# The first expert layer begins with eight tiles listed from the first four batches, and VectorE makes every addition of the expert weights inside the last three batches

## The chip, the core and the metric

The kernel runs on one core of a Trainium2 chip: TensorE (matmuls and 128x128 transposes, called PE in the profile), VectorE (DVE), ScalarE (ACT), GpSimd (POOL) and SyncE (SP, which here only issues DMA transfers). Every engine runs its own program in order and waits on semaphores of the others. The metric is the time of one execution on the device in microseconds (us); lower is better. A measurement of this kernel can tell a change of about 0.5% (5 us) from none.

## The reference

The input x is 8 batches of 256 rows of 512 numbers, so 2048 rows. Two layers follow, each a mixer and a feed-forward with two experts for each row. The part that matters here is the first layer:

```python
# attention over a paged cache, per batch: q from x, a window of 256 keys, softmax, output projection
a = L0_cond(x)
xt = a.reshape(-1, 512)
logits = clip(xt @ gate_w.T, -50, 50)
top_w, top_idx = top_k(logits, 2)            # two of 8 experts for each row
rw = softmax(top_w)
# each expert e has the common matrix W plus its own 4096 sparse cells:
#   delta_e[row, col] += (softmax(expert_atom_weights) @ atoms * sigmoid(importance))[e, cell]
out = xt @ W.T + sum_k rw[k] * (xt @ delta[top_idx[k]].T)
x = x + out
```

The second layer is a linear map with low-rank adapters, then eight experts of two matrices each with the two best experts for each row.

## The kernel before

**Attention.** The work runs in eight periods, one for each batch B. In each period VectorE takes the row maxima of 16 score blocks (`tops`), scales probabilities (`scale`), rotates the next queries (`rope_q`), copies finished rows and routes the batch before (`choose`, `place0`). The order inside a period is written out by hand and is the same for all engines. Between these steps stand five openings, `between(B, 0)` to `between(B, 4)`: the first ahead of the first maximum, the second after two of them, the third after eight, the fourth after ten, the fifth after fourteen. TensorE's projection of the second half of the queries of the next batch but one is named `p1`; SyncE may reload the one query buffer (`load_q`, L358) only after it.

**Expert weights.** For each expert the kernel builds W plus its sparse cells. GpSimd scatters the cells into a table in DRAM (`m_buf`, finished when `mscat` is full). The table comes back in 16 pieces m of 512 KB through two staging buffers (`stage[m % 2]`, fetched by SyncE at L398); VectorE adds W to each piece in two additions of 128x512 (L1686, 32 additions in all) and signals `m_done`. Before the change the additions stand one at each opening of batches 5 and 6, two at each opening of batch 7, and twelve after the batches. The last five pieces have buffers of their own (`tail`, L435), which are free only after the last scores.

**Routing and the expert loop.** `place0` counts how many rows each expert has; GpSimd scatters each row twice into a buffer `rows` sorted by expert (`send`, L633). `tiles(0)` turns the counts into a list of 39 tiles of 128 rows (`ex_i` the expert, `row_i` the first row): 24 full ones (signalled with `r_ok`) and 15 that may be partly filled (`q_ok`). `layer0` then does for each tile: SyncE fetches 128 rows (L441), TensorE transposes them (L736), ScalarE copies the result (L1254), TensorE multiplies by the expert's matrix (four matmuls of 128x512, L730), VectorE scales by the routing weight into `y_sb[t % 2]` (L2037), and GpSimd adds the rows into one of two sums in DRAM (L704, `accumulate`, even tiles into one and odd tiles into the other; VectorE may overwrite `y_sb[s]` only when the addition has landed). Four row buffers let SyncE run two pairs of tiles ahead. The second layer already starts its experts from a list of eight tiles (`early`, L1791), made while its last batches are still being routed.

Before the change the first tile waits for the list of full tiles, for all sixteen pieces and, through SyncE (`xs_sc`), for the rows of all batches:

```python
pe.wait_ge(S["r_ok"], 1)
pe.wait_ge(S["m_done"], 16)
```

## Time and profile before

| what | value |
|---|---|
| runs shown | 1009.72, 1011.19 and 1015.0 us (median 1011.19) |
| profiled execution, first to last instruction | 1013.1 us, 18703 instructions |
| TensorE busy | 953.2 us (94%) |
| VectorE busy | 562.0 us (55%) |
| ScalarE busy | 398.9 us (39%) |
| GpSimd busy | 360.9 us (36%) |

The profiled execution has no separate timing besides its span of 1013.1 us, which lies inside the range of the three runs and 1.9 us above their median.

How the rows below are read. A row of a timeline is: start in us from the beginning of the span, length in us, engine, line of the kernel, operation, what it writes and reads, how many instructions are merged (x), and in brackets how long the engine stood idle ahead of it and what ended that. R is one of the four large SBUF regions and ps is PSUM. SPq is SyncE's DMA queue; the length of its rows is the time of issuing. A row of stretches gives the stretch, its length, and then for PE, weight loads, DVE, ACT and POOL the busy time with the number of instructions, then the share of full clock granted to TensorE, the DMA share and GB/s. Small gaps between dependent VectorE instructions count as not busy in it.

### The profile page before, as it was taken

The page shows a single profiled execution, that of the slowest core. Times are in us where ns is not written, and L with a number is a line of the kernel's source. Part 1 is how long each engine was busy: PE and PEld are TensorE (multiplying, and loading weights), DVE is VectorE, ACT ScalarE, POOL GpSimd, SP SyncE. Part 2 cuts the span into 40 slices and gives each one's busy share as a digit, 9 for nine tenths or more (in the row PEclk, how much of TensorE's full clock was granted, in tenths as well). Part 3 has the DMA queues.
Part 4 walks back from the last instruction along what each step waited for, and adds up shares of the span by engine and source line. Part 5 has one row for each costly group of instructions (what it writes and reads, how often), then busy time and mean ns, then how long its engine had stood idle before and what let it go on. Part 6 is the DMA issues. An engine that isn't in the chain of part 4 may idle for free.

```text
span 1013.1 us, 18703 instructions
## 1 busy us (share of the span) xinstructions
PE 953.2 (94%) x4754; PEld 620.4 (61%) x4755; DVE 562.0 (55%) x2431; ACT 398.9 (39%) x1256; POOL 360.9 (36%) x475
## 2 busy tenths in 40 slices
PE   8998999997988989879999999999999999999997
PEld 3457565554555555534444447888767767767764
DVE  5777758887558789763433442556733333333332
ACT  3643366656555576201111111222524344334332
POOL 3576015666772351113343340333312221211212
PEclk9995699999898999979999999999999999999999
DMA  7864923345236355447898746994745445545431
GB/s 259 262 249 120 343 63 85 94 141 131 56 58 203 128 166 173 147 168 198 196 213 200 183 102 216 351 387 168 222 99 119 102 95 114 115 85 112 100 70 38
DMA packets 82065, 160.35 MB, mean 158 GB/s; under 512 B 17479, under 2 KB 22743, under 8 KB 80464
## 3 DMA queue, kind: packets, MB, share of 16 engines
q1 hardware_dynamic: 45712, 95.39, 28.9%
q0 software_dynamic: 24832, 42.71, 20.5%
q10 hardware_dynamic: 11456, 21.51, 6.5%
q8 instruction: 24, 0.39, 0.2%
q14 instruction: 41, 0.34, 0.1%
HBM read 102.17 MB, written 69.00 MB: 169 GB/s over the span
## 4 chain that ended last, share of the span: by engine, by line
PE 68%; issue 12%; DVE 11%; DMA 4%; DVEq 2%; SPq 1%; ACT 1%; POOL 1%; ACTq 1%; POOLq 0%
PE ps L730 55%; PE ps L736 4%; PE ps L785 2%; DVE R L1662 2%; DVE R L1686 2%; PE ps L792 1%; PE ps L804 1%; PE ps L742 1%; DMA R<-m_buf 1%; DVE R L1651 1%; DMA R<-rows 1%; DMA R<-in_x_t 1%; PE ps L1018 1%; PE ps L827 1%; PE ps L1020 1%
## 5 line engine op out<-in xcount | busy, mean ns | idle before, releaser
L730 PE MATMUL ps<-R 128*128 128x128 f32 (+4 forms) x2768 | 680.1, 401 | 6.4 <-ACT R L1324 1.4
L730 PEld LDWEIGHTS ps<-R 128*128 128x128 f32 x2768 | 416.3, 192 | 219.5 <-issue 202.4
L704 POOL DMA_INDIRECT out_x<-R,tok_i x39 | 60.6, 1554 | 228.0 <-DVEq L2126 138.3
L1324 ACT ACTIVATE R<-ps,inv_f 128x128 f32<-128x128 f32 x156 | 44.5, 368 | 174.8 <-PE ps L730 159.3
L633 POOL DMA_INDIRECT rows<-R,slot_i x64 | 63.8, 997 | 132.8 <-ACT lg L1288 62.8
L704 POOL DMA_INDIRECT acc<-R,tok_i x39 | 60.6, 1555 | 113.4 <-DVE R L2037 110.3
L736 PE MATMUL ps<-ident,R 128*128 128x128 f32 x440 | 66.5, 282 | 20.1 <-issue 7.2
L1146 ACT ACTIVATE R<-R,nmx 128x384 f32<-128x384 f32 x128 | 78.0, 614 | 17.4 <-DVE nmx L1651 13.4
L736 PEld LDWEIGHTS ps<-ident,R 128*128 128x128 f32 x440 | 53.4, 145 | 48.1 <-issue 33.2
L1651 DVE CUSTOM_DVE_ANT_0 R<-ps,R,q_scale 128x384 f32<-128x384 f32 x128 | 76.1, 614 | 9.2 <-issue 9.2
L1316 ACT ACTIVATE R<-R 128x2048 f32 x39 | 74.6, 1913 | 2.1 <-issue 2.0
L2121 DVE TENSOR_TENSOR R<-ps,R 128x512 f32<-128x512 f32 x39 | 27.0, 691 | 87.1 <-PE ps L730 87.1
L785 PE MATMUL ps<-R 64*128 64x384 f32 x256 | 58.7, 553 | 14.0 <-issue 9.2
L1152 ACT ACTIVATE R<-ps 128x384 f32<-128x384 f32 x128 | 55.8, 489 | 34.7 <-PE ps L792 32.8
L641 POOL DMA_INDIRECT m_buf<-tot,cell_i x32 | 53.0, 1657 | 27.9 <-DMA m_buf<-tot,cell_i 22.7
L792 PEld LDWEIGHTS ps<-ident,R 128*128 128x128 f32 x384 | 43.7, 144 | 24.7 <-issue 15.9
L792 PE MATMUL ps<-ident,R 128*128 128x128 f32 x384 | 56.2, 284 | 1.3 <-DVE R L1662 1.1
L1254 ACT ACTIVATE R<-ps 128x512 f32<-128x512 f32 x39 | 23.2, 597 | 83.2 <-PE ps L736 67.7
L1662 DVE TENSOR_SCALAR R<-R,rsum 128x384 f32<-128x384 f32 x128 | 49.8, 431 | 5.0
L2002 DVE COPY meta<-R 128x4 f32<-128x4 f32 x78 | 12.4, 209 | 71.6 <-DMA R<-rows 67.2
L804 PE MATMUL ps<-R 128*64 128x256 f32 x384 | 50.9, 402 | 0.9 <-ACT R L1123 0.8
L785 PEld LDWEIGHTS ps<-R 64*128 64x128 f32 x256 | 25.8, 200 | 36.8 <-issue 21.4
(330 smaller groups left out, 976.9 us busy)
## 6 DMA issues: line engine op xcount, KB each, us to landing
R<-rows SPq DMA_DIRECT2D x78, 258.0 KB, 5.3
R<-in_b SPq DMA_DIRECT2D x39, 256.0 KB
m_buf<-R SPq DMA_DIRECT2D x8, 1024.0 KB, 13.8
R<-m_buf SPq DMA_DIRECT2D x16, 512.0 KB, 4.3
R<-in_fc ACTq DMA_DIRECT2D x16, 512.0 KB
R<-acc SPq DMA_DIRECT2D x32, 256.0 KB
R<-in_fc ACTq DMA_DIRECT2D x8, 1024.0 KB
R<-in_x_t SPq DMA_DIRECT2D x4, 1024.0 KB, 9.0
```

The costliest lines, as they stand in the source:

```text
L633: po.indirect_dma_start(out=rows_d, out_offset=bass.IndirectOffsetOnAxis(ap=slot_i[:, c, t:t + 1], axis=0), in_=rows[:, t, :], in_offset=N ...
L704: po.indirect_dma_start(out=sums[s], out_offset=bass.IndirectOffsetOnAxis(ap=tok_i[:, s:s + 1], axis=0), in_=rows[s], in_offset=None, boun ...
L730: m = pe.matmul(out, lhs(k), rhs(k), start=(k == 0 and first), stop=(k == KC - 1 and last))
L736: m = pe.transpose(out[:, k * P:(k + 1) * P], src[:, k * P:(k + 1) * P], ident[:])
L785: pe.matmul(ps[:, 2 + u % 4, 0:KW], q_t[s][base:base + 64, jj, qt * P:(qt + 1) * P], k_t[s][base:base + 64, p, qt * P:qt * P + KW], start= ...
L792: m = pe.transpose(ps[:, 6 + u % 2, c * P:(c + 1) * P], prob[u % 4][:, c * P:(c + 1) * P], ident[:])
L804: n = pe.matmul(ps[HD * x:HD * (x + 1), 1, KC // 2 * P * (m % 2):KC // 2 * P * (m % 2 + 1)].rearrange("p (i q) -> p i q", q=P), kv[s][:, q ...
L1146: ac.activation(prob[u % 4], msk_s[u % 4], ACT.Exp, bias=nmx[:, u:u + 1], scale=-1.0, accum_out=sums[:, u:u + 1]).then_inc(S["s_exp"], 1)
L1152: ac.activation(prob_t[u // 4 % 2][:, u % 4].rearrange(flat), ps[:, 6 + u % 2, 0:KW], ACT.Copy).then_inc(S["s_pe"], 1)
L1316: ac.activation(fc1_s[s], fc1[:, :, e, :], ACT.Copy).then_inc(S2["k_w"][s], 1)
L1651: ve.tensor_tensor_reduce(out=msk_s[u % 4], in0=ps[:, 2 + u % 4, 0:KW], in1=mask[:, u // NH, :], scale=q_scale[:, B % 2, u:u + 1], scalar= ...
L1662: TS(prob[u % 4], prob[u % 4], rsum[:, u % NH:u % NH + 1], None, ALU.mult).then_inc(S["s_sc"], 1)
```

## The change

A table `ADDS` says how many of the 32 additions stand at each opening of batches 5, 6 and 7: 6, 10 and 16. The buffers `tail` go away, so all 16 pieces pass through the two staging buffers, and `m_done` becomes a pair, one for each buffer. SyncE's fetches move: in batches 4 and 5 behind `load_q`, in batch 6 all of pieces 4 to 7 behind it, and pieces 8 to 15 behind batch 6's four copies into the sums. `early`, in three parts, is made for the first layer too, from the counts of batches 0 to 3, in batch 5 (last opening) and batch 6 (third and fourth opening). TensorE starts on these eight tiles right after its last attention work; the last routing (`last_routing`) is cut in nine steps that VectorE takes one after each of the first nine tiles' scaling, and GpSimd's last scatter comes between the accumulations of tile 0 and tile 1. The clearing of the ends of the sorted buffer (`zero_ends`) moves behind these.

```diff
+ADDS = {5: (0, 2, 1, 2, 1), 6: (2, 2, 2, 2, 2), 7: (3, 3, 3, 3, 4)}
...
+        def add_piece(tensor_tensor, m, q):
+            k, x, e = KC - 1 - m // 4, P * (m % 4), slice(4 * q, 4 * q + 4)
+            return tensor_tensor(m_w[:, k, e, x:x + P], stage[m % 2].rearrange("p (r e) -> p e r", e=NE)[:, e],
+                                 w0_t[:, k, x:x + P].unsqueeze(1).broadcast_to([P, 4, P]), ALU.add)
...
-            fetch_of = {4: (0, 1), 5: (2, 3), 6: (4, 5, 6), 7: (7, 8, 9, 10)}
+            def next_m(*pieces):
+                for m in pieces:
+                    wait(sp, S2["m_done"][m % 2], m // 2)
+                    fetch_m(m)
             for b in range(NB):
                 if b == 4:
                     sp.wait_ge(S["mscat"], 16 * ST)
-                for m in fetch_of.get(b, ())[0:1 if b == 5 else 9]:
-                    wait(sp, S["m_done"], m - 1)
-                    fetch_m(m)
                 if b + 2 < NB:
                     sp.wait_ge(S["bk"], uses(b)["p1"] + 1)
                     load_q(b + 2)
-                for m in fetch_of.get(b, ())[1:] if b == 5 else ():
-                    sp.wait_ge(S["m_done"], m - 1)
-                    fetch_m(m)
-                sp.wait_ge(S["s_pv"], 4 * b + 2)
+                if b == 4:
+                    next_m(0, 1)
+                if b == 5:
+                    next_m(2, 3)
+                if b == 6:
+                    next_m(4, 5, 6, 7)
+                if b < NB - 1:
+                    sp.wait_ge(S["s_pv"], 4 * b + 2)
                 for c in (b, b + 1) if b == 6 else (b,) if b < 6 else ():
                     sp.dma_start(a0[c], x0[c]).then_inc(S["acc_z"], 16)
                     sp.dma_start(a1[c], zero[:, 0:T // P * D]).then_inc(S["acc_z"], 16)
                 if b in (1, 2):
                     e = 4 * (b - 1)
                     sp.dma_start(xs_end[:, e:e + 4, :], zero[:, 0:DX].unsqueeze(1).broadcast_to([P, 4, DX])).then_inc(S["zdone"], 16)
-            sp.wait_ge(S["s_dot"], 16 * NB)
-            for m in range(11, 16):
...
+            next_m(8, 9)
+            sp.wait_ge(S["r_early"], 1)
             for t in (0, 2):
                 rows = rows_of(t)
-                sp.wait_ge(S["xs_sc"], 32 * NT)
+                sp.wait_ge(S["xs_e"], 64 * SEEN)
                 for s in BOTH:
                     fetch(rows[s], t + s, S4["l_in"][t + s])
-            zero_ends(sp, 1, range(NE // 2))
-            with sp.Fori(0, FP // 2 - 1) as h:
+            next_m(*range(10, 16))
+            for i in range(EARLY // 2 - 2):
+                rows0(i, 2 * (i % 2))
+            sp.wait_ge(S["r_ok"], 1)
+            sp.wait_ge(S["xs_sc"], 64 * (NB - SEEN))
+            with sp.Fori(EARLY // 4 - 1, FP // 2 - 1) as h:
                 rows0(2 * h, 0)
                 rows0(2 * h + 1, 2)
+            zero_ends(sp, 1, range(NE // 2))
...
+            def last_rows(b):
...
-            accumulate((d["acc0"], d["acc1"]), y_sb, S2["l_ye"], S2["l_st"])
+            sums = (d["acc0"], d["acc1"]), y_sb, S2["l_ye"], S2["l_st"]
+            last_rows(NB - 2)
+            accumulate(*sums, range(1))
+            last_rows(NB - 1)
+            accumulate(*sums, range(1, NTILE))
...
-            pe.wait_ge(S["s_ot"], 2 * NB)
-            half("h1", 2).then_inc(S["e_in"], 1)
-            half("a1", 3).then_inc(S["e_in"], 1)
-            idle(2, 7)
-            count(at, NB)
-            idle(15, 7)
-            pe.wait_ge(S["r_ok"], 1)
-            pe.wait_ge(S["m_done"], 16)
...
+                    if isinstance(i, int) and i == 0 and s == 0:
+                        count(at, NB, 6)
+            pe.wait_ge(bc, at["rt"])
+            turn_x0(0, 0, 0, 0)
+            pe.wait_ge(S["s_ot"], 2 * NB)
+            half("h1", 4).then_inc(S["e_in"], 1)
+            turn_x0(0, 0, 0, 1)
+            half("a1", 5).then_inc(S["e_in"], 1)
+            pe.wait_ge(S["r_early"], 1)
+            for x in range(2):
+                pe.wait_ge(S2["m_done"][x], 8)
+            layer0(0, 0, BOTH, BOTH)
+            layer0(0, 1, BOTH, BOTH)
+            with pe.Fori(1, EARLY // 4) as h:
+                layer0(h, 0, BOTH, BOTH)
+                layer0(h, 1, BOTH, BOTH)
+            pe.wait_ge(S["r_ok"], 1)
...
-                if i == 1:
+                if i == EARLY // 2:
...
+            adds, begun = add_cells(), early()
 
             def between(B, n):
                 if B == 0 and n < 4 or B in (1, 2) and n in (1, 3):
                     next(index)
-                if B in (5, 6):
-                    next(adds, None)
-                if B == 7:
-                    next(adds, None)
-                    next(adds, None)
+                for _ in range(ADDS[B][n] if B in ADDS else 0):
+                    next(adds)
+                if B == 5 and n == 4:
+                    ve.wait_ge(S["mscat"], 16 * ST)
+                    next(begun)
+                if B == 6 and n in (2, 3):
+                    next(begun)
...
-            for _ in range(2):
-                next(adds, None)
             row_high(at, "h2", NT - 2, 0)
-            for _ in range(3):
-                next(adds, None)
             ve.wait_ge(S["e_in"], 1)
-            TS(lg[:, 1, :], ps[:, 2, D // 2:DG - D // 2], 50.0, -50.0, ALU.min, ALU.max).then_inc(S["e_lg"], 1)
+            TS(lg[:, 1, :], ps[:, 4, D // 2:DG - D // 2], 50.0, -50.0, ALU.min, ALU.max).then_inc(S["e_lg"], 1)
             for _ in choose(0):
                 pass
-            for _ in place0(at, NT - 2):
-                pass
-            ends()
-            for _ in tiles(0):
-                pass
-            for _ in adds:
-                pass
-            ve.wait_ge(S["xs_sc"], 32 * NT)
+            ve.wait_ge(S["xs_e"], 64 * SEEN)
+            def last_routing():
+                for _ in place0(at, NT - 2, 6):
+                    pass
+                yield
+                ends()
+                yield from tiles(0)
...
+                    next(iter(between), None)
                 ve.drain()
             meta0(0, 0, BOTH)
+            listed = last_routing()
+            for i in range(EARLY // 2 + 2):
+                layer0(i // 2, i % 2, BOTH, BOTH, listed)
             mark(x2_rows, 0, NT)
-            with ve.Fori(0, PAIRS // 2 - 1) as h:
+            for _ in listed:
+                pass
+            with ve.Fori(EARLY // 4 + 1, PAIRS // 2 - 1) as h:
```

SyncE's transfers around batches 4 to 7. L358 and L364 load queries, L398, L404 and L435 fetch pieces of the table, L427/L428 and L439/L440 set up the sums. Before:

```order
L398 DMA R<-m_buf 128x1024 [waits mscat]
L398 DMA R<-m_buf 128x1024
L358 DMA R<-in_x_t 128x4x256 [waits bk]
L427 DMA acc<-in_x 16x8192 [waits s_pv]
L428 DMA acc<-R 128x1024
L398 DMA R<-m_buf 128x1024 [waits m_done]
L358 DMA R<-in_x_t 128x4x256 [waits bk]
L398 DMA R<-m_buf 128x1024 [waits m_done]
L427 DMA acc<-in_x 16x8192 [waits s_pv]
L428 DMA acc<-R 128x1024
L398 DMA R<-m_buf 128x1024 [waits m_done] x3
```

Now:

```order
L364 DMA R<-in_x_t 128x4x256 [waits bk,mscat]
L404 DMA R<-m_buf 128x1024 x2
L439 DMA acc<-in_x 16x8192 [waits s_pv]
L440 DMA acc<-R 128x1024
L364 DMA R<-in_x_t 128x4x256 [waits bk]
L404 DMA R<-m_buf 128x1024 [waits m_done_0]
L404 DMA R<-m_buf 128x1024 [waits m_done_1]
L439 DMA acc<-in_x 16x8192 [waits s_pv]
L440 DMA acc<-R 128x1024
L404 DMA R<-m_buf 128x1024 [waits m_done_0]
L404 DMA R<-m_buf 128x1024 [waits m_done_1]
```

The fetches of pieces 0, 1 and 2 moved from ahead of a load of queries to behind it; the load in batch 5, and now piece 2, waits for `p1` through `bk`.

TensorE from the last projection (L730, 128x264, waits `bc,s_ot`) to its first expert tile; L804 is the last sum over values, L742 matmuls that only keep the engine busy, L845 the count of rows. Before:

```order
L804 MATMUL ps<-R 64x256 [waits s_pe]
L804 MATMUL ps<-R 64x256 x5
L730 MATMUL ps<-R 128x264 [waits s_ot]
L730 MATMUL ps<-R 128x264 x3
L730 MATMUL ps<-R 128x256 x4
L742 MATMUL ps<-ident 128x512 x2
L845 MATMUL ps<-selb,tri 128x16 [waits bc,r_sel]
L846 MATMUL ps<-selb,ones 128x16
L742 MATMUL ps<-ident 128x512 x15
L736 MATMUL ps<-ident,R 128x128 [waits l_in_0,m_done,r_ok]
```

Now:

```order
L822 MATMUL ps<-R 64x256 [waits s_pe]
L822 MATMUL ps<-R 64x256 x5
L754 MATMUL ps<-ident,R 128x128 [waits l_in_0,bc]
L754 MATMUL ps<-ident,R 128x128 x3
L748 MATMUL ps<-R 128x264 [waits s_ot]
L748 MATMUL ps<-R 128x264 x3
L754 MATMUL ps<-ident,R 128x128 [waits l_in_1]
L754 MATMUL ps<-ident,R 128x128 x3
L748 MATMUL ps<-R 128x256 x4
L974 TENSOR_LOAD ex_i [waits m_done_1,m_done_0,r_early]
L748 ISA [waits l_xt_0]
L748 MATMUL ps<-R 128x512
```

The transposes of tiles 0 and 1 stand between the last projections, the filler matmuls are gone, and the first tile waits for `r_early` in place of `r_ok`; the count follows tile 0.

## Rows read from the trace of the kernel before

**Rows 1.** The page: span; issues of row fetches (count, size, us to landing).
```profile
span 1013.1 us, 18703 instructions
R<-rows SPq DMA_DIRECT2D x78, 258.0 KB, 5.3
```

**Rows 2.** Stretches: batch 4 (no additions), batch 6, batch 7.
```profile
258.60:295.54 36.94, 36.16 (x194) 22.39 (x195) 27.38 (x128) 23.59 (x89) 28.09 (x33) 0.95 0.29 60
343.20:381.76 38.56, 35.90 (x204) 22.49 (x201) 32.26 (x136) 23.75 (x89) 15.62 (x26) 0.98 0.42 136
381.76:415.30 33.54, 29.14 (x173) 19.14 (x172) 31.10 (x131) 19.80 (x55) 4.03 (x5) 1.00 0.49 156
```

**Rows 3.** Timeline of TensorE from the last attention work to the expert loop.
```profile
417.47 1.52 PE L804 MATMUL ps<-R 128*64 128x256 f32 x12
419.75 3.77 PE L730 MATMUL ps<-R 128*128 128x264 f32 x16 [0.76 <-issue]
...
455.56 3.60 PE L730 MATMUL ps<-R 128*128 x8
...
487.82 3.70 PE L730 MATMUL ps<-R 128*128 x8
```

**Rows 4.** Timeline of VectorE: additions at batches 5, 6, 7 and after.
```profile
305.50 1.07 DVE L1686 TENSOR_TENSOR R<-R 128x512 f32<-128x512 f32 x1 [7.84 <-DMA R<-m_buf]
...
323.87 1.08 DVE L1686 TENSOR_TENSOR R<-R 128x512 f32<-128x512 f32 x1
...
343.20 1.08 DVE L1686 TENSOR_TENSOR R<-R 128x512 f32<-128x512 f32 x1
...
381.76 2.08 DVE L1686 TENSOR_TENSOR R<-R 128x512 f32<-128x512 f32 x2
...
415.30 2.07 DVE L1686 TENSOR_TENSOR R<-R 128x512 f32<-128x512 f32 x2
...
440.36 6.95 DVE L1686 TENSOR_TENSOR R<-R 128x512 f32<-128x512 f32 x7
```

**Rows 5.** Stretches: last `place0`; then its four sends beside `tiles(0)`.
```profile
427.28:429.15 1.87, 1.87 (x5) 0.82 (x5) 1.41 (x11) 0.00 (x0) 0.00 (x0) 1.00 0.00 0
429.32:434.35 5.03, 5.03 (x13) 2.25 (x12) 3.90 (x21) 0.00 (x0) 3.98 (x5) 1.00 0.41 158
```

**Rows 6.** Timeline of GpSimd: accumulations of tiles 3 and 5.
```profile
472.24 1.54 POOL L704 DMA_INDIRECT acc<-R,tok_i  x1 [6.03 <-DVE R L2037]
...
480.36 1.54 POOL L704 DMA_INDIRECT acc<-R,tok_i  x1 [2.77 <-DVE R L2037]
```

**Rows 7.** Timeline of VectorE in the same loop (tiles 5 and 6).
```profile
478.71 0.15 DVE L2035 CAST tok_i<-tok_f 128x1 int32<-128x1 f32 x1 [3.51 <-DMA acc<-R,tok_i]
...
482.09 0.74 DVE L2037 TENSOR_SCALAR R<-ps,w_row 128x512 f32<-128x512 f32 x1
```

**Rows 8.** Timeline of SyncE's issues, batches 4 to 6.
```profile
300.32 0.83 SPq L398 DMA_DIRECT2D R<-m_buf  x2
301.19 0.49 SPq L358 DMA_DIRECT2D R<-in_x_t  x1
...
326.72 0.38 SPq L358 DMA_DIRECT2D R<-in_x_t  x1
327.15 0.51 SPq L398 DMA_DIRECT2D R<-m_buf  x1
...
374.02 0.52 SPq L427 DMA_DIRECT2D acc<-in_x  x1
```

**Rows 9.** Line L398: landing of the eleven pieces fetched there.
```profile
DMA to landing us min/median/max: 3.8/4.3/5.2
```

**Rows 10.** Stretches: `early` in layer two (two parts), transfers after batch 6.
```profile
682.89:685.40 2.51, 2.51 (x15) 2.13 (x13) 1.88 (x14) 0.77 (x3) 0.00 (x0) 1.00 0.94 354
693.37:695.65 2.28, 2.28 (x13) 1.94 (x12) 1.71 (x11) 0.57 (x3) 0.00 (x0) 1.00 0.41 159
374.00:382.00 8.00, 5.50 (x42) 3.69 (x42) 4.91 (x28) 4.30 (x11) 3.91 (x4) 1.00 0.90 314
```

More of the change, by code:

```diff
@@ L134, in program @@
         stage = [words(R2, 10752 + 1024 * s, [1024]) for s in range(2)]
-        tail = [words(R2, 1024 * n, [1024]) for n in range(5)]
         w_o = words(R4, 0, [KC, DG])
@@ L693, in _, with accumulate @@
                         send(a_rows, t, c, S["xs_sc"])
-            def accumulate(sums, rows, made, stored):
-                for t in range(NTILE):
+            def accumulate(sums, rows, made, stored, tiles=range(NTILE)):
+                for t in tiles:
                     s = t % 2
@@ L838, in cell_sums, with count @@
                 m.then_inc(bk, 1)
-            def count(at, n):
+            def count(at, n, b=0):
                 wait(pe, S["r_sel"], n)
@@ L972, in layer0 @@
                         turn_x0(i + 1, h + odd, 2 - 2 * odd, s)
-            for s in range(2):
-                turn_x0(0, 0, 0, s)
-            with pe.Fori(0, FP // 2) as h:
+                    if isinstance(i, int) and i == 0 and s == 0:
[15 more added lines that the diff above has]
+            pe.wait_ge(S["r_ok"], 1)
+            with pe.Fori(EARLY // 4, FP // 2) as h:
                 layer0(h, 0, BOTH, BOTH)
@@ L1250, in layer0 @@
             def layer0(i, slots=BOTH):
-                for s in slots:
+                for s in slots if not isinstance(i, int) or i > 0 else ():
                     ac.wait_ge(S2["l_tx"][s], i + 1)
@@ L1258, in _ @@
                 layer0(i)
+                if i == 0:
+                    for x in range(2):
+                        ac.wait_ge(S2["m_done"][x], 8)
                 if i < 4 * KC:
                     load_fc(fc1, fc1_v, i, 4, S["fc1_d"])
-                if i == 1:
+                if i == EARLY // 2:
                     zero_ends(ac, 1, range(NE // 2, NE))
@@ L1761, in place, with place0 @@
                 yield
[L1763 removed]
+            def place0(at, t, b=0):
                 wait(ve, bk, at["rt"] + 1)
                 ve.memset(junk[:, 3:4], 0.0)
[L1766 removed]
+                return place(a_rows, t, 0, ps[:, b, 0:2 * NE], ps[:, b, 2 * NE:4 * NE], (bc, 1))
             def ends():
@@ L2016, in tokens, with layer0 @@
                 ve.scalar_tensor_tensor(tok_f[:], tok_f[:], -1.0, meta[:, :, 0], ALU.add, ALU.add)
-            def layer0(h, odd, slots, after):
+            def layer0(h, odd, slots, after, between=()):
                 i = 2 * h + odd
@@ L2093, in _ @@
             begun = early()
+            next(begun)
             linear(SEEN + 1, False, True, begun)
@@ L2134, in _ @@
             ve.wait_ge(S["x2_e"], 64 * SEEN)
-            next(late)
+            while not next(late):
+                pass
             layer1(0, BOTH, BOTH)
-            next(late)
+            for _ in late:
+                pass
             with ve.Fori(1, PAIRS - 2) as i:
```

89 lines of the change are left out of this document (36 added, 53 removed).

## The prediction, written before the run

> **What bounds the kernel now.** I read the page first for the span [rows 1], then the table of stretches, to see which engine is full in each batch [rows 2], and then the timelines around the places that the change touches. Three things are to be seen. First, in the attention batches TensorE and VectorE are both close to full: batch 4, which has no additions, takes 36.94 us with TensorE busy 36.16; batch 6 with five additions takes 38.56, and VectorE's busy time there is 32.26 where it was 27.38. So five additions cost a batch next to nothing, since they fill time that VectorE had left; what is left after them is the question. Second, between the last attention work on TensorE (the last sum over values, 417.47 + 1.52 = 418.99) and the matmul of expert tile 1 (455.56) lie 36.6 us [rows 3], in which VectorE makes its last twelve additions, the last seven of them from 440.36 to 447.31 [rows 4]; tile 0's transposes follow these. Third, the expert loop is even: tiles 1 to 9 start 4.03 us apart (487.82 - 455.56, over 8), of which the matmul is 3.60 [rows 3].
>
> **The change part by part.** I use the clock of the run before and ask what each part adds or takes away.
>
> *The start of the expert loop: -27.1.* TensorE's new order after 418.99 is: transposes of tile 0 (0.43, the difference of 4.03 and 3.60), which fit in its wait until 419.75 for ScalarE's copy of the last heads; the last two projections, 3.77 us together [rows 3], with tile 1's transposes between them (0.43); reading the two expert numbers (0.26, my estimate from the gap between pace and work). Tile 0's matmul then starts at 419.75 + 3.77 + 0.43 + 0.26 = 424.2, tile 1's at 428.2, plus 0.2 for the count: 428.4. Before it was 455.56. What covers this: the rows of tiles 0 to 3 are fetched before batch 7, and the last addition lies at batch 7's last opening, 10 us ahead of the end.
>
> *The ninth tile: +3.5.* With T as the end of tile 0's matmul, tile 8's transposes are wanted after the matmul of tile 6, at T + 6 x 4.03 = T + 24.2. Its row number comes from `last_routing`. VectorE scales tile 0 (0.74), runs `place0` (1.87 [rows 5]) and GpSimd sends the last batch's rows, four sends that fill some 5 us (3.98 busy in the stretch of 5.03 [rows 5]): until about T + 8. Only then comes the accumulation of tile 1, and its landing is what VectorE needs before it may scale tile 3: 478.71 - 472.24 = 6.5 after its start [rows 6, 7], so T + 14.5. From an odd tile to the next even one VectorE took 482.09 - 478.71 = 3.4 [rows 7]; with a step of the routing between (5.03 in four steps, 1.3 each) tile 4 is scaled at T + 19.9, and the step after it gives `r_ok` at T + 21.5. SyncE reads two row numbers (1 to 1.5 us, an estimate from the length of its programs) and the rows land 5.3 after the issue [rows 1]: T + 28.2. TensorE waits 4.0. The loop of odd accumulations went round in 8.1 us (480.36 - 472.24 [rows 6]) where two matmuls with transposes need 2 x 3.9, so a little is won back afterwards; I take 3.5, with 0 and 8 as bounds (0 if SyncE and the landing are 4 us quicker; 8 if the sends delay one more round).
>
> *Batch 5: +7.8.* The fourth opening now holds the second half of piece 1 and the first half of piece 2. Piece 2 is fetched behind the load of queries, which waits for the projection `p1`. The same place in the run before: load at 326.72, next piece at 327.15 [rows 8]; pieces landed 3.8 to 5.2 after issue, 4.3 in the median [rows 9]: 331.4. VectorE comes to the opening at 323.87 [rows 4], as before, since it has made three additions by then in both versions; one addition takes it to 324.9, and it waits 6.5 us (5.9 to 7.5). Behind the wait on VectorE stand the maxima of blocks 10 and 11, and for these wait ScalarE's exponentials and TensorE's last score blocks, so the whole second half of the batch moves. One more addition at 6.95 / 7 = 1.0 [rows 4] and the first part of `early` (0.25, a tenth of the first part in [rows 10]) make 7.8.
>
> First the row, then the rule: the pieces of 512 KB landed in 3.8 us at best [rows 9]. The Trainium skill (DMA: Bandwidth & Descriptors, Anatomy of one DMA) fits a transfer as about 2.0 us plus bytes over 436 GB/s, an estimate of 3.2 us for such a piece. By that the waits for pieces would shrink by about 1 us each and the sum below would be near -1; the trace does not agree, its fastest piece being slower, and the sum goes by the rows.
>
> *The head of batch 5: 0.* Before, the first addition stood at the first opening and waited 7.84 us for piece 0, until 305.50 [rows 4]. Now two maxima go first, but the fetch at 300.32 stands behind the load of queries that came second at 301.19 [rows 8], another 512 KB, so that piece 0 lands 1 to 2.5 us later. Both halves of piece 0 then follow at once. The stall moves by one opening and hardly changes: between -1.5 and +1.5.
>
> *Batch 6: +8.5.* Five more additions (5.2) and the rest of `early` (2.51 - 0.25 + 2.28 = 4.5 [rows 10]) are 9.7 us of VectorE. Not busy are 38.56 - 32.26 = 6.3 us [rows 2], but `early` itself, a block that waits for nothing, is busy for 1.88 of 2.51 [rows 10]: a good part of "not busy" is the gap between dependent instructions. I take 1.2 us as truly free; the bounds are 3.4 (all 6.3 free) and 9.7 (none). Pieces 4 to 7 come in time: each is fetched at least an opening ahead.
>
> *Batch 7: +8.7.* Six more additions are 6.2 (2.08 for two [rows 4]); 33.54 - 31.10 = 2.4 are not busy [rows 2], which I take as gaps; bounds 3.8 and 6.2. Then the two staging buffers. Piece 8 is wanted at the first opening, 381.76 [rows 4], and is now fetched behind the four copies into the sums, issued from 374.02 [rows 8]; the queues moved 314 GB/s in the 8 us after 374 [rows 10], 2.5 MB, of which the copies are 2.1: piece 8 is through at 382 and landed at 383, a wait of 1.2. Piece 10 can be fetched when piece 8 is used up, stands behind four row fetches, and is wanted about 4 us later: 1.0. Piece 13 has about 4 us too: 0.3. The others have 6 or more. Together 2.5; bounds 0 and 6.
>
> *At nothing.* The twelve additions that leave the tail are in the -27.1. `zero_ends` moves behind tile 9 on ScalarE and behind the full tiles on SyncE: SyncE runs two pairs (16 us) ahead of TensorE with a landing of 5.3, which hides it; without that cover it would cost about 2 us. The second layer runs the same instructions as before.
>
> Sum: -27.1 + 3.5 + 7.8 + 0 + 8.5 + 8.7 = +1.4. Against the profiled span of 1013.1 that is 1014.5; the span lies 1.9 above the median of the runs shown, so I put it on the median of 1011.2: **1012.6 us**. Nearly everything won at the start of the expert loop is spent before it.
>
> **Rivals.**
> - *VectorE has room (chance 0.22).* If all that is not busy in batches 6 and 7 takes additions, batch 6 costs 3.4 and batch 7 3.8 + 2.5, and the sum is -27.1 + 3.5 + 7.8 + 3.4 + 6.3 = -6.1: 1005. For it: five additions were free in batch 6 against batch 4. Against it: the share of gaps in `early` is a quarter, and a quarter of 38.56 is more than the 6.3.
> - *The ninth tile comes a round late (chance 0.30), on the other side.* If the four sends hold up the accumulation of tile 1 further, or the rows of tile 8 land slowly beside ScalarE's weight loads, TensorE waits 8 to 10 rather than 4: +6 to +8, 1017 to 1019. It decides when `r_ok` comes later than T + 17.4 (24.2 less 5.3 and 1.5); each us after that is one of waiting, and my T + 21.5 is already past it. Against it: the row fetches of the other tiles landed in 5.3 in the median.
> - *The change does not do what it says (0.05).* If the first tile still waited for something of the last batch, such as its rows, the 27.1 would be gone and 25 added: about 1037. Against it: the order shows no such wait.
>
> **How the numbers follow.** My case has 0.43 and by itself the range 1008 to 1017. The others lie outside on both sides, so the range that holds 8 in 10 is 1005 to 1020.5. 0.5% (5 us) is about what a measurement of this kernel tells from no change: faster than 1006.1 is the first rival, 0.22; slower than 1016.3 is most of the second, the third, and the edge of mine, 0.32; 0.46 remain.
>
> **What the profile after would show.** Tile 1's matmul about 8 us after the last sum over values, where 36 lay; in batch 5 VectorE standing 6 to 7 us ahead of one addition, released by the transfer from `m_buf`; batch 6 some 47 us and batch 7 some 42 us long; TensorE standing about 4 us ahead of the transposes of tile 8. I am wrong if batches 6 and 7 lengthen by less than half of this, if piece 2 is there when VectorE wants it, or if the ninth tile waits much more or not at all.

## The result and the profile after

The changed kernel takes 1027.0 us in the median (1022.5 to 1030.5), the kernel before 1010.5 beside it: 1.0147 times as long (the ratio is taken from the single runs and is not the quotient of the two medians), with a 95% interval of 1.0098 to 1.0196. The prediction was 1012.6 us with a range up to 1020.5, so it was wrong: the loss is about 15 us where 1.4 was forecast. The profiled execution has a span of 1028.2 us, 15.1 more than the one before [rows 1].

TensorE counts the routed rows once for each batch (`count`, two small matmuls), and up to the end of batch 7 in the same place of the program in both kernels, so the stretches from count to count show where the time went. The rows are those of batch 5, batch 6, batch 7 and of the expert loop (from the matmul of tile 1 to the first matmul of the linear layer); the columns are the bounds, the length, then busy time and instructions of PE, PEld, DVE, ACT and POOL, the granted clock, the DMA share and GB/s. First the kernel before:

```profile
294.11:337.97 43.86, 36.08 (x196) 22.69 (x195) 31.51 (x132) 23.98 (x88) 21.26 (x39) 0.92 0.53 164
337.97:376.38 38.41, 35.90 (x196) 22.29 (x195) 32.38 (x136) 23.64 (x88) 14.81 (x26) 0.96 0.40 128
376.38:411.78 35.40, 28.71 (x172) 18.44 (x171) 31.38 (x130) 20.63 (x57) 5.37 (x6) 1.00 0.48 165
455.56:613.35 157.79, 156.60 (x468) 75.37 (x467) 60.71 (x264) 26.00 (x57) 60.63 (x39) 1.00 0.76 180
```

The same four stretches of the changed kernel:

```profile
294.37:349.59 55.22, 41.15 (x196) 24.54 (x195) 33.33 (x135) 23.87 (x88) 21.88 (x39) 0.85 0.45 145
349.59:396.45 46.86, 39.71 (x196) 24.18 (x195) 41.12 (x166) 24.09 (x88) 15.49 (x25) 0.93 0.36 116
396.45:443.55 47.10, 34.09 (x173) 21.90 (x171) 36.73 (x134) 20.81 (x57) 4.44 (x5) 0.82 0.49 169
459.49:628.31 168.82, 159.45 (x470) 76.75 (x467) 71.16 (x327) 25.89 (x57) 64.48 (x43) 0.98 0.77 184
```

Batch 5 grew by 11.4 us, batch 6 by 8.5, batch 7 by 11.7 and the expert loop by 11.0; from the count that ends batch 7 to the matmul of tile 1 (411.78 to 455.56 before, 443.55 to 459.49 now) 27.8 were won. With 0.3 ahead of batch 5 and 0.1 behind the loop that is the 15.1. One thing shows only in TensorE's busy time and in its granted clock: TensorE runs the same 196 instructions of batch 5 in 41.15 us of busy time where it took 36.08, at a granted clock of 0.85 for 0.92, and those of batch 7 in 34.09 for 28.71, at 0.82 for 1.00. So of the 11.4 us of batch 5 TensorE stood 6.3 (14.1 for 7.8) and took 5.1 more for the same work, and of the 11.7 of batch 7 it stood 6.3 and took 5.4 more: a stretch in which TensorE has to stand can cost a second time, by the slower clock behind it.

Three waits of VectorE for a piece stand in the attention batches, where the kernel before had one of 7.84 us [rows 4]. The timeline of VectorE (start, length, operation, and in brackets the idle time ahead of it and what ended that):

```profile
307.96 2.06 DVE L327 TENSOR_TENSOR R<-R 128x512 f32<-128x512 f32 x2 [7.99 <-DMA R<-m_buf]
...
334.77 1.07 DVE L327 TENSOR_TENSOR R<-R 128x512 f32<-128x512 f32 x1 [7.58 <-DMA R<-m_buf]
...
406.44 2.06 DVE L327 TENSOR_TENSOR R<-R 128x512 f32<-128x512 f32 x2 [6.41 <-DMA R<-m_buf]
```

They are pieces 0, 2 and 8. SyncE's issues show what each stood behind: the load of queries (L364) ahead of pieces 0 and 1 and again ahead of 2 and 3, and the four copies into the sums (L439, L440) ahead of 8 and 9; the old order stands in [rows 8]:

```profile
300.31 0.38 SPq L364 DMA_DIRECT2D R<-in_x_t  x1
300.73 1.05 SPq L404 DMA_DIRECT2D R<-m_buf  x2
...
329.31 0.38 SPq L364 DMA_DIRECT2D R<-in_x_t  x1
329.74 0.98 SPq L404 DMA_DIRECT2D R<-m_buf  x2
...
394.09 0.52 SPq L439 DMA_DIRECT2D acc<-in_x  x1
...
396.93 1.21 SPq L404 DMA_DIRECT2D R<-m_buf  x2
```

The timeline of TensorE at the head of the loop has the two stalls, ahead of the transposes of tile 8 and of the matmul of tile 10; the matmul behind each is slow (4.61 and 5.39 us where the others take 3.60):

```profile
459.49 3.68 PE L748 MATMUL ps<-R 128*128 x8
...
485.30 1.12 PE L754 MATMUL ps<-ident,R 128*128 128x128 f32 x4 [2.76 <-DMA R<-rows]
486.20 4.61 PE L748 MATMUL ps<-R 128*128 x8
...
501.31 5.39 PE L748 MATMUL ps<-R 128*128 x8 [2.32 <-ACT R L1282]
```

Tile 10's stall was not forecast: ScalarE issues its four zeroing transfers in one go, 4.64 us, ahead of the copy (L1282) that this matmul needs:

```profile
495.84 4.64 ACTq L335 DMA_DIRECT2D rows<-zrow  x4
500.58 0.60 ACT L1282 ACTIVATE R<-ps 128x512 f32<-128x512 f32 x1 [6.46 <-issue]
```

### The profile page after: what moved, and what is told of

The parts are those of the page before. It is cut to its first block, busy times and chain, and to the rows that moved or that the text cites. A ratio compares the mean times of both kernels' runs of the same rounds, so it can differ in the third digit from the quotient of the medians.

```text
span 1028.2 us, 18622 instructions
## 1 busy us (share of the span) xinstructions
PE 954.2 (93%) x4720; PEld 624.6 (61%) x4721; DVE 564.8 (55%) x2456; ACT 399.4 (39%) x1256; POOL 359.8 (35%) x475
## 4 chain that ended last, share of the span: by engine, by line
PE 56%; DMA 18%; DVE 11%; issue 6%; POOL 4%; DVEq 3%; SPq 1%; ACT 1%; ACTq 1%; POOLq 0%
PE ps L748 47%; DMA acc<-R,tok_i 8%; DMA m_buf<-tot,cell_i 5%; PE ps L754 3%; DMA R<-m_buf 3%; DVE R L327 2%; PE ps L803 2%; POOL m_buf L654 1%; PE ps L822 1%; PE ps L810 1%; DVE R L1693 1%; DMA R<-rows 1%; DMA R<-in_x_t 1%; DVE R L1682 1%; PE ps L1042 1%
## 5 line engine op out<-in xcount | busy, mean ns | idle before, releaser
L803 PE MATMUL ps<-R 64*128 64x384 f32 x256 | 62.7, 565 | 25.5 <-DVE nmx L1682 18.8
L754 PE MATMUL ps<-ident,R 128*128 128x128 f32 x440 | 66.7, 281 | 15.8 <-DVE nmx L1682 8.2
L810 PE MATMUL ps<-ident,R 128*128 128x128 f32 x384 | 58.3, 291 | 1.2 <-DVE R L1693 1.1
L1282 ACT ACTIVATE R<-ps 128x512 f32<-128x512 f32 x37 | 22.0, 597 | 71.9 <-PE ps L754 62.2
## 6 DMA issues: line engine op xcount, KB each, us to landing
m_buf<-R SPq DMA_DIRECT2D x8, 1024.0 KB, 11.7
```

The costliest lines, as they stand in the source:

```text
L754: m = pe.transpose(out[:, k * P:(k + 1) * P], src[:, k * P:(k + 1) * P], ident[:])
L803: pe.matmul(ps[:, 2 + u % 4, 0:KW], q_t[s][base:base + 64, jj, qt * P:(qt + 1) * P], k_t[s][base:base + 64, p, qt * P:qt * P + KW], start= ...
L810: m = pe.transpose(ps[:, 6 + u % 2, c * P:(c + 1) * P], prob[u % 4][:, c * P:(c + 1) * P], ident[:])
```

## The experiments

Lengths in us, each from one profile; times relative to runs of the kernel before on the same chip.

| kernel | median us | ratio (95%) | batch 5 | batch 6 | batch 7 | end of batch 7 to tile 1 | loop |
|---|---|---|---|---|---|---|---|
| before | 1010.5 | 1 | 43.9 | 38.4 | 35.4 | 43.8 | 157.8 |
| changed | 1027.0 | 1.0147 (1.0098 to 1.0196) | 55.2 | 46.9 | 47.1 | 15.9 | 168.8 |
| 1 pieces ahead of queries | 1015.1 | 1.0013 (0.9988 to 1.0037) | 47.8 | 46.9 | 47.3 | 15.9 | 164.9 |
| 2 pieces 8, 9 ahead of copies | 1020.5 | 1.0073 (1.0043 to 1.0104) | 60.5 | 45.0 | 45.3 | 15.9 | 164.4 |
| 3 head of the loop | 1025.3 | 1.0125 (1.0089 to 1.0161) | 57.4 | 45.0 | 46.9 | 16.0 | 165.1 |
| 4 all three | 1014.7 | 0.9997 (0.9973 to 1.0021) | 49.0 | 45.2 | 45.2 | 15.9 | 164.8 |
| 5 weights behind the loop | 1029.0 | 1.0171 (1.0135 to 1.0206) | 61.0 | 45.0 | 46.8 | 16.0 | 159.1 |
| 6 before, zeroing late | 1012.6 | 1.0015 (0.9984 to 1.0047) | 47.8 | 35.2 | 34.1 | 42.9 | 156.6 |
| 7 small additions | 1003.6 | 0.9923 (0.9893 to 0.9953) | 52.1 | 38.4 | 39.1 | 16.0 | 164.4 |
| 8 all, and three more | 1011.7 | 1.0012 (0.9984 to 1.0039) | 50.3 | 45.7 | 42.7 | 16.0 | 163.8 |
| 9 queries ahead of the scatter | 1000.9 | 0.9889 (0.9853 to 0.9925) | 40.0 | 46.4 | 41.3 | 15.9 | 163.7 |
| 10 GpSimd shares | 997.7 | 0.9853 (0.9833 to 0.9874) | 41.0 | 46.7 | 39.0 | 16.2 | 163.4 |
| 11 half the weights behind | 1005.6 | 0.9934 (0.9913 to 0.9954) | 40.3 | 47.6 | 43.9 | 15.9 | 154.4 |

A stage differs between profiles of the same code: batch 5 of the changed kernel takes 55.2, 57.4, 60.5 and 61.0 (kernels 2, 3 and 5 have the same batch 5), batches 5 and 6 of the kernel before 43.9 and 47.8, 38.4 and 35.2 (kernel 6 has the same attention). A difference of one stage under some 3 us, in batch 5 under 5, tells nothing by itself.

### 1. Pieces ahead of the loads of queries

```diff
+                if b == 4:
+                    next_m(0, 1)
+                if b == 5:
+                    next_m(2)
                 if b + 2 < NB:
                     sp.wait_ge(S["bk"], uses(b)["p1"] + 1)
                     load_q(b + 2)
-                if b == 4:
-                    next_m(0, 1)
                 if b == 5:
-                    next_m(2, 3)
+                    next_m(3)
```

> Pieces 0, 1 and 2 are fetched ahead of the loads of queries, as the kernel before did; the rest is the changed kernel. Theory L (late pieces): what the change lost before the expert loop is mostly VectorE standing still for pieces that come late (7.99, 7.58 and 6.41 us in the profile, against 7.84 before). Then the wait for piece 2 goes and that for piece 0 falls to 5 or 6 us, and the time falls by 8 to 10 us, from 1027 to 1017 to 1019. Rival V (VectorE is full): the additions themselves, at 1.0 us each, make the batches longer, and a wait that goes is filled by work that waits elsewhere: the time falls by 0 to 3 us.

Theory L held, and by more than the 8 to 10 us that it forecast: 1.0013, some 13 us less than the changed kernel. The wait for piece 2 is gone (VectorE's opening at 323.48 takes two additions without idle time), that for piece 0 fell only from 7.99 to 7.21:

```profile
306.64 2.06 DVE L327 TENSOR_TENSOR R<-R 128x512 f32<-128x512 f32 x2 [7.21 <-DMA R<-m_buf]
...
323.48 2.08 DVE L327 TENSOR_TENSOR R<-R 128x512 f32<-128x512 f32 x2
```

Batch 5 is 7.4 us shorter than in the changed kernel's profile, and 10 to 13 shorter than in the three others: a wait of some 7.6 cost its length or more.

### 2. Pieces 8 and 9 ahead of the copies

```diff
                 if b == 6:
-                    next_m(4, 5, 6, 7)
+                    next_m(4, 5, 6, 7, 8, 9)
...
-            next_m(8, 9)
             sp.wait_ge(S["r_early"], 1)
```

> Pieces 8 and 9 are fetched ahead of the four copies into the sums, as soon as their buffers are free; the rest is the changed kernel. Theory L: the wait of 6.41 us at the first opening of batch 7 goes and the time falls by 5 to 6.5 us, to about 1021. Rival M (the wait moves): the copies then stand in the way of pieces 10 to 12, or the addition of piece 12 waits for the copies, and the time falls by 0 to 2 us.

In the profile rival M is right: piece 8 is there, and the wait stands four additions later, 5.51 us for 6.41.

```profile
411.14 2.05 DVE L327 TENSOR_TENSOR R<-R 128x512 f32<-128x512 f32 x2 [5.51 <-DMA R<-m_buf]
```

Batch 7 fell by 1.9 us, which is within the scatter. The time fell by 0.7%, but the intervals overlap, and no stage of this profile answers to so much; that stays open.

### 3. The head of the loop

```diff
-                if i == EARLY // 2:
-                    zero_ends(ac, 1, range(NE // 2, NE))
+                if NE // 2 <= i < NE:
+                    zero_ends(ac, 1, [i])
...
-                    next(iter(between), None)
+                    for _ in range(3 if between != () and i == 1 and s == 0 else 1):
+                        next(iter(between), None)
```

> ScalarE's four zeroing transfers are spread over the pairs 4 to 7 instead of standing together at pair 4, and the three routing steps that end in r_ok are made together after the scaling of tile 2; the rest is the changed kernel. Theory S (two stalls of TensorE at the head of the loop, 2.76 us ahead of the transposes of tile 8 and 2.32 ahead of the matmul of tile 10, each with a slow matmul behind it, 1.0 and 1.8 us more): both go, and the time falls by 6 to 8 us, to 1019 to 1021. Rival O (the round of the odd accumulations sets the pace of the whole loop): the tiles start earlier and wait later for the sums, and the time falls by 0 to 3 us.

Rival O held: 1.0125 for 1.0147, with intervals that overlap. Both stalls are gone, and TensorE now waits for VectorE's scaled tiles (`y_sb`, L2052) once in nearly every pair:

```profile
496.55 3.69 PE L748 MATMUL ps<-R 128*128 x8 [0.82 <-DVE R L2052]
...
505.37 3.70 PE L748 MATMUL ps<-R 128*128 x8 [0.82 <-DVE R L2052]
...
514.31 3.27 PE L748 MATMUL ps<-R 128*128 x7 [0.93 <-DVE R L2052]
```

The loop takes 165.1 us, as long as in kernels 1, 2 and 7 (164.4 to 164.9), which keep both stalls. The loss has only moved. In kernels 1, 2 and 7 the matmul of tile 12 starts 49.6 to 51.1 us after that of tile 1, where the kernel before has 44.3, and the next twelve tiles take 46.5 to 47.4 (47.0 before); here tile 12 starts at 44.0, and the next twelve take 53.1. That the accumulations would have taken in those kernels what the stalls took is argued and not shown, since this kernel changes two things at once. The 168.8 of the changed kernel's own profile is the longest of four with that loop.

### 4. All three

> All the edits of the three kernels beside it together. If theories L and S hold, the gains add up: 19 to 24 us less than the changed kernel, 1003 to 1008, faster than the kernel before by 0.3 to 0.7%. If the additions fill VectorE (V) and the accumulations set the pace of the loop (O): at most 6 us less, 1021 or more.

It has the edits of 1 to 3. The gains did not add up: 0.9997, between the two forecasts and no more than the first edit alone within the intervals. VectorE waits 6.85 us for piece 0 and 5.39 in batch 7, and the loop keeps its 165.

### 5. The weights of layer two behind the loop

```diff
-                if i < 4 * KC:
-                    load_fc(fc1, fc1_v, i, 4, S["fc1_d"])
...
             layer0(PAIRS - 1, LAST)
+            for i in range(4 * KC):
+                load_fc(fc1, fc1_v, i, 4, S["fc1_d"])
```

> The changed kernel with the sixteen loads of layer two's expert weights (512 KB each, 8 MB) issued after the last tile of the expert loop instead of one for each of the first sixteen pairs. In the runs so far the loop takes 164 to 169 us from the matmul of tile 1 to the end of its idle matmuls, with and without the two stalls at its head, where the kernel before took 157.8. Theory D (the transfers of the loop set its pace: the DMA engines are busy for 0.85 to 0.93 of the stretch, and the change moved 2 MB of zeroing and sends of rows into it, so that an accumulation lands in 7.3 us instead of 6.3): without the 8 MB an accumulation lands in 6 us or less, the loop falls to 150 to 156 us, TensorE's own pace, and the time falls by 8 to 12 us if the loads are still in time for layer two. Rival O (the round of the odd accumulations is set by the engines' hand-overs alone): the loop stays at 164 to 168.

The time did not fall (the loads are late for layer two, which takes 12 us more), but the loop is on theory D's side: 159.1 us, less than O's 164 to 168 and more than the 150 to 156 that D forecast. The landing of the accumulations in 80 us of the loop (484 to 564), minimum, median and maximum, in the changed kernel and then in this one:

```profile
L718 POOL DMA_INDIRECT acc<-R,tok_i x18: 1542/1550/1551, 483.6 to 560.3; - x18
...
DMA to landing us min/median/max: 4.9/6.2/9.0
```

```profile
L718 POOL DMA_INDIRECT acc<-R,tok_i x20: 1542/1550/1552, 488.3 to 562.9; - x20
...
DMA to landing us min/median/max: 4.7/4.9/6.7
```

With 8 MB less beside them they land in 4.9 for 6.2, and 20 start in the window where 18 did.

### 6. The kernel before with the late zeroing alone

```diff
-            zero_ends(sp, 1, range(NE // 2))
             with sp.Fori(0, FP // 2 - 1) as h:
                 rows0(2 * h, 0)
                 rows0(2 * h + 1, 2)
+            zero_ends(sp, 1, range(NE // 2))
...
-                if i == 1:
+                if i == 4:
                     zero_ends(ac, 1, range(NE // 2, NE))
```

> The kernel before with one part of the change alone: the eight zeroing transfers of layer one (258 KB each) are made inside the expert loop, SyncE's four behind the full tiles and ScalarE's four at pair 4, instead of ahead of the loop and at pair 1. Theory D: 1 MB more moves inside the loop at 200 GB/s, so the loop grows by 3 to 5 us and the kernel by 0.3 to 0.5%, beside a stall of TensorE of up to 4 us at pair 5. Rival O: only the stall at pair 5 shows, and it is won back by the end: no change beyond 2 us.

Rival O is right in the profile. From the matmul of tile 1 on the loop takes 156.6 us, where the kernel before has 157.8, and the stretch ahead of it 42.9 for 43.8; D's 3 to 5 us did not come. The time is unchanged, though its interval does not shut out D's 0.3%.

```profile
447.51:604.10 156.59, 154.62 (x469) 75.11 (x467) 61.04 (x264) 26.01 (x57) 60.63 (x39) 1.00 0.79 188
```

In the 80 us that begin 25 us after the matmul of tile 1 the core moved 222 GB/s, and 199 in the kernel before, so more went beside the accumulations and the loop kept its length. It is one profile, of one of the quickest of ten executions (1004.0 us; the median is 1012.6).

### 7. Additions of 16 columns

```diff
-            return tensor_tensor(m_w[:, k, e, x:x + P], stage[m % 2].rearrange("p (r e) -> p e r", e=NE)[:, e],
-                                 w0_t[:, k, x:x + P].unsqueeze(1).broadcast_to([P, 4, P]), ALU.add)
+            return tensor_tensor(m_w[:, k, e, x:x + 16], stage[m % 2].rearrange("p (r e) -> p e r", e=NE)[:, e, 0:16],
+                                 w0_t[:, k, x:x + 16].unsqueeze(1).broadcast_to([P, 4, 16]), ALU.add)
```

> The changed kernel with every addition cut to 16 of its 128 columns, so that seven eighths of the expert weights are never formed; the fetches and all waits for pieces stay. Theory V' (VectorE is full, an addition in batches 6 and 7 costs its own length of 1.0 us): from one count of the routing to the next, batch 6 falls from 46.9 to 38 to 40 us and batch 7 from 47.1 to 39 to 41; batch 5 falls by 2 to 3 us from 55.2 since its two waits for pieces stay. The time falls by 16 to 20 us. If VectorE has room: batches 6 and 7 fall by 3 us or less each.

V' held, with 0.9923 by some 23 us instead of the 16 to 20 forecast. The kernel leaves seven eighths of the expert weights unformed. Batches 6 and 7:

```profile
344.82:383.22 38.40, 35.47 (x196) 21.67 (x195) 32.41 (x164) 23.67 (x88) 13.55 (x25) 1.00 0.42 135
383.22:422.36 39.14, 31.30 (x172) 20.19 (x171) 24.30 (x136) 20.52 (x57) 4.42 (x5) 0.91 0.59 210
```

Ten additions of 1.04 us in batch 6 became ten of 0.22, 8.2 us less, and the batch fell by 8.5, to the length of before. TensorE's clock is 1.00 again and its busy time 35.47. Batch 7 fell by 8.0 with its waits for pieces still in it.

### 8. All edits, and three more

```diff
-ADDS = {5: (0, 2, 1, 2, 1), 6: (2, 2, 2, 2, 2), 7: (3, 3, 3, 3, 4)}
+ADDS = {5: (0, 0, 2, 2, 2), 6: (2, 2, 2, 2, 2), 7: (3, 3, 3, 3, 4)}
...
-                for c in (b, b + 1) if b == 6 else (b,) if b < 6 else ():
+                for c in {5: (5, 6), 6: (7,), 7: ()}.get(b, (b,)):
...
-                if i < 4 * KC:
-                    load_fc(fc1, fc1_v, i, 4, S["fc1_d"])
+                if 3 <= i:
+                    load_fc(fc1, fc1_v, i - 3, 4, S["fc1_d"])
```

> The edits of the first four kernels together (pieces ahead of loads and copies, zeroing one transfer for each pair, routing steps early) and three more: batch 5 makes its six additions at its last three openings, two each, so that none stands ahead of the landing of piece 0; the copies into the sums for batch 6 are issued a batch earlier; and the loads of layer two's weights begin three pairs later. Theories L and D: the stall of 6.85 us for piece 0 and that of 5.4 at the third opening of batch 7 go, and the loop comes down from 165 to 158 to 160: 993 to 1000, faster than the kernel before by 1 to 2%. If the waits only move on or the loop keeps its pace: 1008 or more.

A miss: 1.0012. VectorE no longer waits for piece 0, yet batch 5 takes 50.3 us, because TensorE stands for something else:

```profile
310.17 5.39 PE L749 MATMUL ps<-R 128*128 128x512 f32 x8 [9.06 <-DMA R<-in_x_t]
```

That is the load of the queries of batch 6, which SyncE issues behind its wait for the last scatter of cells. The wait for piece 0 had covered it. With the weights started later the loop takes 163.8 us for 164.8, which is within the scatter.

### 9. The queries ahead of the scatter

```diff
-                if b == 4:
-                    sp.wait_ge(S["mscat"], 16 * ST)
-                if b == 4:
-                    next_m(0, 1)
                 if b == 5:
                     next_m(2)
                 if b + 2 < NB:
                     sp.wait_ge(S["bk"], uses(b)["p1"] + 1)
                     load_q(b + 2)
+                if b == 4:
+                    sp.wait_ge(S["mscat"], 16 * ST)
+                    next_m(0, 1)
```

> The eighth kernel with one line moved: the load of the queries of batch 6 no longer waits for the last scatter of cells, as it does in every kernel so far; pieces 0 and 1 are fetched behind it. In the eighth kernel VectorE no longer waits for piece 0, yet batch 5 takes 50.3 us from count to count, and TensorE stands 9.1 us for the queries. Theory Q (two transfers wait for the scatter at the head of batch 5, and whichever is wanted first holds the engines): with neither wanted before it is there, batch 5 falls to 41 to 43 us, and the time by 7 to 9 us, to 1003 to 1005. Rival: a third thing is late there (the keys of batch 6, or the routing), and batch 5 stays above 47.

Theory Q held: batch 5 falls to 40.0 us and the time to 0.9889. The load now starts at 284.29, 16 us ahead of where it stood in the changed kernel (300.31):

```profile
284.29 0.38 SPq L364 DMA_DIRECT2D R<-in_x_t  x1
302.73 0.81 SPq L404 DMA_DIRECT2D R<-m_buf  x2
```

### 10. GpSimd makes twelve of the additions

```diff
+            def share(m):
+                po.wait_ge(S["eaw_ok"], m - 2)
+                po.wait_ge(S2["mstage"][m % 2], 16 * (m // 2 + 1))
+                add_piece(po.tensor_tensor, m, 1).then_inc(S2["m_done"][m % 2], 1)
...
-ADDS = {5: (0, 0, 2, 2, 2), 6: (2, 2, 2, 2, 2), 7: (3, 3, 3, 3, 4)}
+ADDS = {5: (0, 0, 2, 2, 2), 6: (2, 1, 1, 1, 1), 7: (2, 0, 2, 2, 2)}
```

> The ninth kernel, with GpSimd making the second half of pieces 4 to 15, twelve of the 32 additions, so that batches 6 and 7 hold six and eight additions of VectorE where they held ten and sixteen. Theory V' (an addition costs a full batch its own length on VectorE): batch 6 falls by 4 us and batch 7 by 4 to 6, less up to 3 us where GpSimd is slower and a buffer comes free later: 5 to 9 us less than the ninth kernel. Rival G: the two engines hold each other up at their memory, VectorE's instructions beside an addition of GpSimd grow longer, or GpSimd takes over 3 us for one, and nothing is won.

It is the fastest, 997.7 us and 0.9853 of the kernel before; against kernel 9 the 3 us are not clear, since the intervals overlap. Batch 7 went from 41.3 to 39.0, batch 6 stayed (46.4 and 46.7), although it has four additions of VectorE fewer. How much of the whole is V' and how much G is not told apart, but G is seen in single instructions. An addition takes GpSimd 1.52 us and VectorE 1.08, and where they overlap VectorE's is longer:

```profile
392.44 1.52 POOL L327 TENSOR_TENSOR R<-R 128x512 f32<-128x512 f32 x1 [4.31 <-DVE R L327]
```

```profile
391.28 1.08 DVE L327 TENSOR_TENSOR R<-R 128x512 f32<-128x512 f32 x1
392.94 1.89 DVE L327 TENSOR_TENSOR R<-R 128x512 f32<-128x512 f32 x1 [0.58 <-DMA R<-m_buf]
```

GpSimd's ended at 393.96 and VectorE's, begun at 392.94, at 394.83, 0.87 behind it. The Trainium skill (SBUF — State Buffer, Who interferes with whom) says that the two share a pair of ports which one holds for a whole instruction while the other stands; by that VectorE's would end about its own 1.1 after GpSimd's, an estimate from the row above, and the trace agrees within some 0.2 us.

Batch 6 has the same. VectorE's busy time there fell only from 39.87 us in kernel 9 to 39.20 here:

```profile
335.09:381.52 46.43, 39.78 (x197) 23.30 (x195) 39.87 (x162) 24.11 (x88) 15.19 (x25) 0.93 0.50 167
```

```profile
330.28:377.02 46.74, 40.70 (x197) 23.88 (x195) 39.20 (x158) 24.12 (x88) 21.24 (x29) 0.89 0.46 156
```

Four additions are gone, but other instructions of VectorE grew beside GpSimd's. The largest is a conversion of 128 by 8 numbers, which takes 0.17 us in kernel 9 and 2.03 here:

```profile
358.94 1.53 POOL L327 TENSOR_TENSOR R<-R 128x512 f32<-128x512 f32 x1
```

```profile
358.48 2.03 DVE L1845 CAST ex_i<-tot 128x8 int32<-128x8 f32 x1
```

### 11. Half of the weights behind the loop

```diff
-                if 3 <= i:
-                    load_fc(fc1, fc1_v, i - 3, 4, S["fc1_d"])
+                if 3 <= i and i % 2:
+                    load_fc(fc1, fc1_v, i // 2 - 1, 4, S["fc1_d"])
...
+            for m in range(PAIRS // 2 - 2, 4 * KC):
+                load_fc(fc1, fc1_v, m, 4, S["fc1_d"])
```

> The ninth kernel, with eight of the sixteen loads of layer two's weights issued behind the expert loop instead of inside it, the other eight one in every second pair. Theory D: the loop falls from 164 to 159 to 161 us, and 4 MB behind it fit into the time until layer two wants them (16 loads cost 12 us there, 8 MB at some 300 GB/s take 27, so some 15 us are free): 3 to 5 us less than the ninth kernel. Rival: layer two waits for the weights by what the loop wins.

D again for the loop, and the rival for the time. The loop falls to 154.4 us, with TensorE busy all the time:

```profile
442.15:596.59 154.44, 154.44 (x470) 75.23 (x468) 70.82 (x327) 25.66 (x57) 64.50 (x43) 1.00 0.79 190
```

What lies behind it grows from 397.9 to 406.6 us (spans less the end of the loop, 1000.3 - 602.43 and 1003.2 - 596.59), so that kernel 11 comes out slower than 9 by the medians (1005.6 and 1000.9 us; the intervals just overlap).

The round of the odd accumulations, from the start of one to the start of the next, goes with the length of the loop. TensorE needs 7.74 us for two tiles (2 x 3.87). On average from tile 3 to tile 31 the round is 7.86 us in the kernel before, 7.74 in kernel 11, 7.98 in kernel 5, 7.97 in kernel 6, 8.26 to 8.34 in kernels 1 to 4 and 7 to 10, and 8.58 in the changed kernel. VectorE goes on with the buffer of an odd tile 6.3 us after the start of its accumulation in the kernel before (mean of tiles 7 to 27), 6.9 in the changed kernel, 7.0 in kernel 9, 6.2 in kernel 11 and 6.45 in kernel 6.

## Why the prediction was wrong

**The start of the loop, -27.1: right.** From the last projections to the matmul of tile 1 lie 459.49 - 451.52 = 8.0 us, 8.65 were forecast, and 27.8 were won.

**The ninth tile, +3.5, and the rest of the loop: the wait came, two steps failed.** The chain to `r_ok` was right within a microsecond, and TensorE waited 2.76 us for 4.0, since the rows of tile 8 landed 3.7 us after their issue and not 5.3. But the loop lost 11.0, of which some 7 show in the other kernels with all the weights inside (163.4 to 165.1 for 157.8). The first step that failed is "At nothing": the cover for `zero_ends` was argued for SyncE alone. On ScalarE the issue of the four transfers takes 4.64 us, TensorE waits 2.32 for the copy behind it, and its next matmul takes 1.8 longer. The second is the pace behind the ninth tile: I took the round of the odd accumulations from the run before and a little as won back. The round went from 7.86 to 8.58 us, and it is still 8.26 to 8.34 where both stalls are gone (kernels 3, 4, 8, 9 and 10). The weights' transfers beside it are part of the cause: with half of them out of the loop it falls to 7.74 and the loop by 9.3 us (kernel 11 against 9). But the kernel before has all of them in its loop too, and what the change added that lengthens the round stays open. The late zeroing by itself does not lengthen the loop of the kernel before (kernel 6). The last four sends of rows, 1 MB that moved into the loop as well, and the new order of the tiles were not tried apart.

**Batch 5, +7.8 and 0 for its head: the waits as forecast, a term missing.** The wait for piece 2 came where it was forecast, 7.58 for 6.5. Piece 0 landed 2.5 us later than before, at the far end of what I had allowed, but the stall for it moved by one opening and kept its length, 7.99 for 7.84, as forecast. What stood in no term is the slower clock behind the two waits: TensorE's busy time grew by 5.1 us. In sum 11.4, and 13 to 17 in the other profiles of the same batch. That the order of the fetches is what cost this is shown by kernel 1, which changes nothing else and wins some 13 us back.

**Batch 6, +8.5: right within the scatter**, 8.5 in the profile and 6.6 in kernels 2, 3 and 5 (45.0), and its reason too (kernel 7). Here as well TensorE's busy time grew, from 35.90 to 39.71 us. The rival that VectorE has room fell with it.

**Batch 7, +8.7: the waits were mis-sized.** VectorE waited 6.41 us for piece 8 where I had 1.2, and 2.5 for all pieces. I had the copies start 7.7 us ahead of the opening, by the run before, and drain at 314 GB/s; they started 5.9 ahead (394.09 to 400.03), and piece 8 landed 9.5 us after its issue. The clock fell to 0.82 in this batch, and TensorE's busy time grew by 5.4 us, which stood in no term either. The additions themselves seem to cost less than the 6.2 that I took, by an estimate: with all but 2.85 us of waiting gone (kernel 8) batch 7 takes 42.7, so 42.7 - 2.9 - 35.4 = 4.4.

The estimate of 3.2 us for a piece, by the Trainium skill (DMA: Bandwidth & Descriptors, Anatomy of one DMA), would have put the sum near -1, still further from what came. That section of the Trainium skill gives its fit for transfers that GpSimd issues, and these are issued by SyncE. The sixteen pieces landed in 4.7 us in the median, so the trace does not agree:

```profile
R<-m_buf SPq DMA_DIRECT2D x16, 512.0 KB, 4.7
```

The terms that missed, batch 5 (+3.6), batch 7 (+3.0) and the loop (+7.5), all erred to the same side. In batch 7 a landing was read from the run before and used where the change had put 2 MB of copies just ahead of it; in the loop the round was read from the run before; and in batches 5 and 7 the slower clock behind a stall was left out. None of the rivals was the one that happened; the one on the slower side had the right sign for another reason, a longer wait ahead of tile 8, and that wait was shorter. (In the third rival 1012.6 without the 27.1 gives 1039.7 and not 1037; nothing hangs on it.)

## What to carry to other kernels

A transfer that one engine's lead hides still takes its issuing time on another engine that has no lead: ask for each engine what stands behind the issue (here 4.64 us on ScalarE ahead of a copy that TensorE wanted). See what in a loop waits for a landing, since what moves beside it can set the pace: 4 MB less in the loop made it 9.3 us shorter (kernel 11 against 9). Look at every transfer behind a wait on the same queue: kernel 9 came from 1.0012 to 0.9889 with one load put ahead of a wait that it did not need, and the wait for something else had hidden it until then. And where TensorE is to stand for some microseconds, count the slower clock behind the stall too.

## What the runs showed of the hardware

In each of the long stalls of TensorE in batch 5 the granted clock fell to 0.50, the lower of its two levels (1.2 and 2.4 GHz), and it stayed there for several microseconds of the work that followed (it was 0.50 from 310 to 314 us); the same instructions took 41.15 us of busy time for 36.08. An accumulation landed in 4.9 us in the median without the weights beside it and in 6.2 with them, in the same 80 us of two kernels (5 and the changed one). One addition of 128 by 512 took GpSimd only 1.52 us, 1.4 times VectorE's 1.08; where the two overlapped, VectorE's took 1.89, and a conversion of 0.17 us took 2.03.
